# A Mamba-2 mixer with cross-attention and feed-forward on eight cores: the scans of two pairs of heads back to back

## The chip, the cores and the metric

The kernel runs on the 8 cores of one Trainium2 chip, each on its own 8 of the 64 sequences; no data goes between cores. The metric is device time in microseconds of the slowest core, from one launch. Each core has TensorE (PE), VectorE (DVE), ScalarE (ACT), GpSimd (POOL) and SyncE (SP, which issues nearly all loads here), each with its own instruction stream; they meet at semaphores.

## The reference

`x` is 64 sequences of 64 tokens of width 256. Three blocks follow one another, each with a residual and a layer norm:

```python
x = _layernorm(x + mixer(x))        # 48 heads of 64 channels, state of 128, conv of 4 taps
x = _layernorm(x + xattn(x, ctx))   # 32 heads of 8, rotary positions
x = _layernorm(x + ffn(x))          # 704 hidden, integer weights
```

The change is in the mixer. Its core, per head:

```python
proj = rms(x) @ in_proj_w.T                  # -> z, xc, B, C, dt
xc = silu(causal_conv4(xc) + conv_b)         # taps over the tokens
h = exp(A * dt) * h + B_t * x_t              # the scan over 64 tokens
y_t = h . C_t + D * x_t
out = (rms(y) * silu(z)) @ out_proj_w.T
```

## The kernel before

A core holds T = 512 tokens in TILES = 4 tiles of 128 (two sequences in each). The 48 heads go in PAIRS = 24 pairs; a pair is 128 inner channels, one full partition axis. The scan is done in matrix form: within a sequence, y is the product of the tokens' activations with a 64 x 64 matrix of decays times B.C (`e_sb`), plus what the initial state gives.

One loop over k = 0..23 runs on each engine, in an order written out by hand. For pair k TensorE does, in this order:

- `gate_in(k)` (L503): six products of 512 columns in float32r, into bank 1 (`b_z`). It waits for `gate`, VectorE's yz(k-1), which reads that bank.
- `scan(k)` (L514): 16 small float32 products of 64 x 64 (32 instructions, each in two passes), xt(k) with e_sb(k), into the first 256 columns of banks 4 and 5 (`y_banks`). It waits for the tokens (`xt`, ScalarE), for the decay matrix (`m`, GpSimd L1534) and for y(k-1), which reads the same banks.
- `initial(k)` (L531): three products of 512 columns, float32r, into bank 2; waits for `ce(k-1)`.
- `to_tokens(k+1)` (L489): four float32 transposes of the convolved channels `acc` into bank 3 (`b_xt`); waits for the taps of that pair and for ScalarE to have read the tokens before.
- `conv_in(k+3)` (L448): six products of 512 columns into bank 0; waits for the taps of pair k+2.
- at k = 1, 5, 9, 13, 17 (`batch_after`), three `difference` products (L463), for the decays of pairs k+3 to k+5, into banks 3, 2 and the second 256 columns of banks 4 and 5 (`y_rest`). The fourth, of pair k+6, comes after `gate_in(k+1)`. The scan behind it waits for the first three decays (L518).
- `out_proj(k-1)` (L541): four products of 256 columns in float32, two passes each, 8 instructions, accumulating in banks 6 and 7.

ScalarE per pair: round_zh (L910), square (L1004), silu_z (L1008), round_wx (L904), tokens(k+1) (L998, the silu that fills `xt`), conv(k+3) (L926). Where a batch is due: a table load (L1057), three decays (L919), and in the next turn the fourth decay and a table load back (L1026). VectorE per pair: rest_zh(k+1) (L1245), ce (L1273), y (L1279), yz (L1287), now and then weights of the last block (L1293 after yz of pairs 8, 10, 12 and 14; L1263 twice after yz of pairs 15, 17 and 21), then taps(k+3) (L1237 three times, L1241). At pairs 2 to 5 a rotation of keys follows (L1226). GpSimd per pair: rest_wx(k+5) (L1510, waits for ScalarE's L904), in every fourth turn dd (L1521), gd(k+2) (L1526), the decay matrix m(k+2) (L1534), ssq(k-1) (L1597). SP's queue in turn k: loads of zr, wx, at odd k eb, and wo, which waits for out_proj(k-1).

`xt`, `yz` and `y` have two buffers each (k % 2), `acc` three.

Of the kernel before, what the change touches and what calls it, by code (L numbers as in the profile page):

```python
# [23 lines left out]
SEQS, S, D = 64, 64, 256  # L24
T = SEQS * S // CORES
TILES = T // P
# [4 lines left out]
HEADS, HP, N = 48, 64, 128  # L31
INNER = HEADS * HP
PAIRS = HEADS // 2
# [9 lines left out]
BATCH = 4  # L43
E_RING = 2 * BATCH
LN_EXP, SILU = "natural_log_exp_and_others", "silu_and_others"
BATCH_AT = 1

# [65 lines left out]
def program(nc, d, out):  # L113
    ctx = ExitStack()
    with ctx:
# [59 lines left out]
        xt = sb("xt", [P, 2, TILES, P])  # L175
# [101 lines left out]
        y_rest = y_banks[:, :, TILES * S:2 * TILES * S]  # L277
        diff_banks = [bank[i] for i in (4, 5, 6, 7)]
# [154 lines left out]
        def _(pe):  # L433
# [29 lines left out]
            def difference(k):  # L463

                if k < BATCH:
                    if k == 0:
                        pe.wait_ge(s["sta_in"], 16 * 4)
                        pe.wait_ge(s["mask"], 2)
                elif k % BATCH == 0:
                    pe.wait_ge(s["xt"], k - BATCH + BATCH_AT + 2)  # L470
                elif k % BATCH == 1:
                    pe.wait_ge(s["ce"], k - 1 - BATCH + BATCH_AT + 1)
                elif k % BATCH == 2:
                    pe.wait_ge(s["y"], k - 2 - BATCH + BATCH_AT + 1)
                else:
                    pe.wait_ge(s["decay"], k - 2)
# [12 lines left out]
            def to_tokens(k):  # L489
# [6 lines left out]
                if k >= 2 and len(batch_after(k - 2)):  # L496
                    pe.wait_ge(s["decay"], batch_after(k - 2).stop)
# [16 lines left out]
            def scan(k):  # L514
# [3 lines left out]
                if k >= 1 and len(batch_after(k - 1)):  # L518
                    pe.wait_ge(s["decay"], batch_after(k - 1).stop - 1)
                if k >= 1:  # L520
                    pe.wait_ge(s["y"], k)
                else:
                    pe.wait_ge(s["decay"], BATCH)
                for t in range(TILES):
                    for b, h in ((0, 0), (1, 1), (0, 1), (1, 0)):
                        r = slice(b * S, (b + 1) * S)
                        last = pe.matmul(y_banks[h * HP:(h + 1) * HP, b, t * S:(t + 1) * S],  # L527
# [115 lines left out]
            for k in range(PAIRS):  # L643
# [4 lines left out]
                scan(k)  # L648
                if k:
                    initial(k)  # L650
                if k + 1 < PAIRS:
                    to_tokens(k + 1)
# [6 lines left out]
                if k >= 1:  # L659
                    out_proj(k - 1)  # L660
# [238 lines left out]
        def _(act):  # L899
# [120 lines left out]
            for k in range(PAIRS):  # L1020
# [25 lines left out]
                if k + 1 < PAIRS:  # L1046
                    tokens(k + 1)
                if len(batch_after(k)):
                    round_zh(k + 2)
# [110 lines left out]
        def _(dve):  # L1160
# [105 lines left out]
            for k in range(PAIRS):  # L1266
# [8 lines left out]
                if k == 0:  # L1275
                    dve.wait_ge(s["p_in"], 1)
                if k >= 2:
                    dve.wait_ge(s["sq"], k - 1)
                dve.tensor_tensor(y[:, k % 2].rearrange("p (t b s) -> p t b s", b=2, s=S),  # L1279
                                  y_banks[:, :, 0:TILES * S].rearrange("p b (t s) -> p t b s", s=S),  # L1280
# [496 lines left out]
```

## Time and profile before

| | us |
|---|---|
| median of 3 runs | 284.67 |
| lowest and highest | 265.71, 285.09 |
| profiled execution | 266.25 |
| its span, slowest core (core 2) | 264.5 |
| spans of the eight cores | 260.4 to 264.5 |

The loop over pairs runs from about 30 to 184 us of the span. Of the rest, the front (norms, B, C, dt, first pairs) takes 30 us and the attention and feed-forward blocks the last 80. In a timeline, a row gives the start in us, the duration, the engine, the line, the operation, the tiles and how many instructions are merged in it; in brackets stands the engine's idle time before it and what ended it. A matmul's duration is longer than the time until the next can start, so starts are what to subtract. L437 is the helper `products`: `xh,zh` is gate_in, `xh,wx` conv_in, `ch,zh` initial.

### The profile page before, as it was taken

How to read it: one execution, taken by the hardware profiler on the slowest of the kernel's cores; microseconds unless marked ns; L12 is line 12 of the kernel's file. 1: busy time of each engine (PE TensorE's matmuls, PEld its weight loads, DVE VectorE, ACT ScalarE, POOL GpSimd, SP SyncE). 2: the span in 40 equal slices, each digit the busy share in tenths (PEclk: the TensorE clock that was granted, in tenths of full speed). 3: DMA queues.
4: the chain of work that ended last, by engine and by line, in shares of the span. 5: the costliest groups of instructions: out<-in, count | busy, mean ns of one | idle time of the engine just before them, and what ended most of it. 6: DMA issues, size and time to landing. Idle time of an engine off the chain costs nothing.

```text
span 264.5 us, 6171 instructions; the slowest of 8 cores (260.4 to 264.5 us)
## 1 busy us (share of the span) xinstructions
PE 249.9 (95%) x2289; PEld 204.3 (77%) x2289; DVE 207.9 (79%) x359; ACT 161.3 (61%) x320; POOL 178.0 (67%) x181
## 2 busy tenths in 40 slices
PE   8599889999999999999999999999988999998992
PEld 8587568888887788888888878887865787887991
DVE  0489986899889978897898979994699949546474
ACT  4666977645874688558855794443338687734440
POOL 3586991899999856996599959997446873400011
PEclk9999999999999999999999999999999779999998
DMA  6862899765726463425251414100000000000002
GB/s 134 230 179 70 133 169 208 213 146 158 214 79 191 122 169 125 133 76 152 69 156 48 135 48 137 37 2 0 1 2 0 2 2 2 4 0 2 1 0 79
DMA packets 19111, 24.02 MB, mean 91 GB/s; under 512 B 3922, under 2 KB 16182, under 8 KB 19082
## 3 DMA queue, kind: packets, MB, share of 16 engines
q1 hardware_dynamic: 18378, 22.94, 33.3%
q10 hardware_dynamic: 704, 0.69, 1.2%
q8 instruction: 18, 0.29, 0.5%
q14 instruction: 11, 0.09, 0.1%
HBM read 22.80 MB, written 0.82 MB: 89 GB/s over the span
## 4 chain that ended last, share of the span: by engine, by line
PE 69%; DVE 14%; ACT 4%; issue 4%; POOL 3%; DMA 3%; SPq 1%; POOLq 0%; ACTq 0%; DVEq 0%
PE psum L437 33%; PE psum L548 13%; PE psum L527 5%; PE psum L500 3%; PE psum L808 3%; PE psum L793 3%; DMA wx_raw<-wx 3%; DVE acc L1237 3%; PE psum L757 2%; PE psum L780 2%; PE psum L826 2%; POOL edge L1566 1%; DVE raw_d L1263 1%; PE psum L483 1%; DVE y L1279 1%
## 5 line engine op out<-in xcount | busy, mean ns | idle before, releaser
L1237 DVE SCALAR_TENSOR_TENSOR acc<-psum,par,acc 128x504 f32<-128x504 f32 (+2 forms) x72 | 52.8, 733 | 7.5 <-ACT acc L926 4.7
L548 PE MATMUL psum<-wo_raw,yz 128*128 128x256 f32 x192 | 45.6, 379 | 0.0
L548 PEld LDWEIGHTS psum<-wo_raw,yz 128*128 128x128 f32 x192 | 35.7, 189 | 5.0
L437 PE MATMUL psum<-xh,zh 128*128 128x512 f32 x96 | 37.8, 435 | 0.8 <-DVE yz L1287 0.8
L437 PE MATMUL psum<-xh,wx 128*128 128x512 f32 x96 | 35.9, 415 | 0.2 <-DVE acc L1241 0.2
L1534 POOL TENSOR_TENSOR e_sb<-e_sb,gd 128x512 f32<-128x512 f32 x24 | 32.8, 1368 | 1.8
L1510 POOL TENSOR_TENSOR wx<-wx_raw,wx 128x256 fp32r<-128x256 f32 x24 | 18.0, 754 | 22.9 <-ACT wx L904 22.6
L1506 POOL TENSOR_TENSOR rl<-rl,mhalf 128x1 f32<-128x1 f32 (+2 forms) x9 | 5.5, 615 | 41.1 <-DVE rl L1335 41.1
L1526 POOL TENSOR_TENSOR gd<-g_sb,dd 128x512 f32<-128x512 f32 x24 | 32.1, 1338 | 0.5
L1597 POOL TENSOR_TENSOR ssq<-ssq,sq 128x512 f32<-128x512 f32 x22 | 30.5, 1386 | 0.5 <-ACT sq L1004 0.5
L1008 ACT ACTIVATE psum<-psum 128x512 f32<-128x512 f32 x24 | 14.0, 582 | 23.0 <-PE psum L437 23.0
L926 ACT ACTIVATE acc<-psum,par 128x512 f32<-128x512 f32 x24 | 18.6, 776 | 12.2 <-PE psum L437 12.2
L1273 DVE TENSOR_TENSOR ce<-psum,eb 128x512 f32<-128x512 f32 x24 | 16.4, 685 | 11.0 <-PE psum L437 10.9
L998 ACT ACTIVATE xt<-psum 128x512 f32<-128x512 f32 x24 | 14.3, 594 | 14.6 <-PE psum L500 14.5
L437 PEld LDWEIGHTS psum<-xh,zh 128*128 128x128 f32 x96 | 18.0, 188 | 5.9 <-issue 2.1
L437 PEld LDWEIGHTS psum<-xh,wx 128*128 128x128 f32 x96 | 18.0, 188 | 4.3 <-issue 0.6
L437 PE MATMUL psum<-ch,zh 128*128 128x512 f32 x48 | 21.3, 444 | 0.0
L527 PEld LDWEIGHTS psum<-e_sb,xt 64*64 64x64 f32 x768 | 13.4, 134 | 9.2 <-issue 8.5
L1287 DVE SCALAR_TENSOR_TENSOR yz<-y,par,psum 128x512 f32<-128x512 f32 x24 | 17.9, 748 | 1.5 <-ACT psum L1008 0.7
L1245 DVE TENSOR_TENSOR zh<-zr_raw,zh 128x384 fp32r<-128x384 f32 x24 | 19.0, 791 | 0.1
L437 PE MATMUL psum<-xl,zh 128*128 128x512 f32 x48 | 18.8, 391 | 0.0
L437 PE MATMUL psum<-xl,wx 128*128 128x512 f32 x48 | 18.8, 391 | 0.0
(199 smaller groups left out, 615.1 us busy)
## 6 DMA issues: line engine op xcount, KB each, us to landing
eb<-ec_rows SPq DMA_DIRECT2D x24, 256.0 KB, 4.2
zr_raw<-zr SPq DMA_DIRECT2D x24, 192.0 KB, 3.6
wx_raw<-wx SPq DMA_DIRECT2D x24, 128.0 KB, 4.7
wo_raw<-wo SPq DMA_DIRECT2D x24, 128.0 KB, 2.5
raw<-f_w SPq DMA_DIRECT2D x4, 352.0 KB, 3.8
raw_d<-f_wd SPq DMA_DIRECT2D x3, 256.0 KB, 3.3
out<-xo SPq DMA_DIRECT2D x4, 128.0 KB, 1.8
aux_raw<-aux_w ACTq DMA_DIRECT2D x1, 320.0 KB, 5.4
```

What stands on the lines that cost most here:

```text
L437: last = pe.matmul(into, lhs, rhs, start=i == 0, stop=i == len(parts) - 1)
L527: last = pe.matmul(y_banks[h * HP:(h + 1) * HP, b, t * S:(t + 1) * S], xt[r, k % 2, t, h * HP:(h + 1) * HP], e_sb[r, k % E_RING, h, t], st ...
L548: last = pe.matmul(b_o[t // 2][:, t % 2 * D:(t % 2 + 1) * D], yz[:, k % 2, t * P:(t + 1) * P], wo_raw[:, k % O_RAW], start=k == 0 and t % ...
L926: act.activation(acc[:, k % PRE], x_bank(k), ACT.Identity, scale=par[:, k, C_W + TAPS - 1:C_W + TAPS], bias=par[:, k, C_CB:C_CB + 1]).then ...
L1237: dve.scalar_tensor_tensor(a3[:, :, j:S], x3[:, :, 0:S - j], par[:, k, TAPS - 1 - j:TAPS - j], a3[:, :, j:S], ALU.mult, ALU.add).then_inc( ...
L1245: dve.tensor_tensor(zh[:, k % 2, 1], zr_raw[:, k % Z_RAW], zh[:, k % 2, 0].bitcast(F32), ALU.subtract).then_inc(s["zh_lo"], 1)
L1273: dve.tensor_tensor(ce[:], b_init, eb[:, k // 2 % 2, k % 2], ALU.mult).then_inc(s["ce"], 1)
L1287: dve.scalar_tensor_tensor(yz[:, k % 2], y[:, k % 2], par[:, k, C_IW:C_IW + 1], b_z, ALU.mult, ALU.mult).then_inc(s["gate"], 1)
L1510: pool.tensor_tensor(wx[:, k % X_SPLIT, 1], wx_raw[:, k % X_RAW], wx[:, k % X_SPLIT, 0].bitcast(F32), ALU.subtract).then_inc(s["wx_lo"], 1)
L1526: pool.tensor_tensor(gd[:, k % 2], spread(g_sb[:], 1, 2), spread(dd[:, k % BATCH], 2, TILES), ALU.add).then_inc(s["gd"], 1)
L1534: pool.tensor_tensor(e_sb[:, k % E_RING], e_sb[:, k % E_RING], gd[:, k % 2], ALU.mult).then_inc(s["m"], 1)
L1597: pool.tensor_tensor(ssq[:], ssq[:], sq[:, k % 2], ALU.add).then_inc(s["ssq"], 1)
```

## The change

From pair 2 on (`TWIN_FROM`), TensorE runs scan(k) and scan(k+1) back to back at even k, and none at odd k. For that both pairs' tokens are transposed at the odd pair before: to_tokens(k+1), out_proj(k-1), to_tokens(k+2), then conv_in(k+3). Pair 1, whose own scan stays single, does this too. At even k from 2 on there is no to_tokens, and out_proj stays at the end. Odd pairs' scans write the second 256 columns of banks 4 and 5 (`y_half`). Only the first scan of two waits for y and for the decays of a batch. VectorE's y(k) waits for both scans of an even k. ScalarE does tokens for two pairs at odd k, with round_zh between them where a batch follows. The order of conv, table load and decays on ScalarE, of GpSimd and of SP is unchanged.

```diff
+        def y_half(k):
+            return y_banks[:, :, k % 2 * TILES * S:(k % 2 + 1) * TILES * S]
+        def scans_of(k):
+            if k < TWIN_FROM:
+                return (k,)
+            return (k, k + 1) if k % 2 == 0 else ()
+        def tokens_after(k):
+            if k + 1 < TWIN_FROM:
+                return (k + 1,)
+            return (k + 1, k + 2) if k % 2 == 1 and k + 1 < PAIRS else ()
 ...
                 elif k % BATCH == 0:
-                    pe.wait_ge(s["xt"], k - BATCH + BATCH_AT + 2)
+                    pe.wait_ge(s["xt"], k - BATCH + BATCH_AT + 3)
 ...
-                if k >= 2 and len(batch_after(k - 2)):
-                    pe.wait_ge(s["decay"], batch_after(k - 2).stop)
+                if k >= 3 and len(batch_after(k - 3)):
+                    pe.wait_ge(s["decay"], batch_after(k - 3).stop)
 ...
-            def scan(k):
+            def scan(k, first):
                 pe.wait_ge(s["xt"], k + 1)
                 pe.wait_ge(s["m"], k + 1)
-                if k >= 1 and len(batch_after(k - 1)):
-                    pe.wait_ge(s["decay"], batch_after(k - 1).stop - 1)
-                if k >= 1:
-                    pe.wait_ge(s["y"], k)
-                else:
-                    pe.wait_ge(s["decay"], BATCH)
+                if k == first:
+                    if k >= 1 and len(batch_after(k - 1)):
+                        pe.wait_ge(s["decay"], batch_after(k - 1).stop - 1)
+                    if k >= 1:
+                        pe.wait_ge(s["y"], k)
+                    else:
+                        pe.wait_ge(s["decay"], BATCH)
 ...
-                scan(k)
+                for i in scans_of(k):
+                    scan(i, k)
                 if k:
                     initial(k)
-                if k + 1 < PAIRS:
+                if len(tokens_after(k)) == 2:
+                    to_tokens(k + 1)
+                    out_proj(k - 1)
+                    to_tokens(k + 2)
+                elif len(tokens_after(k)) == 1:
                     to_tokens(k + 1)
 ...
-                if k >= 1:
+                if k >= 1 and len(tokens_after(k)) != 2:
                     out_proj(k - 1)
 ...
-                if k + 1 < PAIRS:
-                    tokens(k + 1)
-                if len(batch_after(k)):
-                    round_zh(k + 2)
+                for n, i in enumerate(tokens_after(k)):
+                    if n == 1 and len(batch_after(k)):
+                        round_zh(k + 2)
+                    tokens(i)
 ...
-                if k == 0:
-                    dve.wait_ge(s["p_in"], 1)
+                dve.wait_ge(s["p_in"], k + len(scans_of(k)) if scans_of(k) else k + 1)
```

## Rows read from the trace of the kernel before

**Rows 1.** The page: span, busy time of each engine, the chain by engine.
```profile
span 264.5 us, 6171 instructions; the slowest of 8 cores (260.4 to 264.5 us)
PE 249.9 (95%) x2289; PEld 204.3 (77%) x2289; DVE 207.9 (79%) x359; ACT 161.3 (61%) x320; POOL 178.0 (67%) x181
...
PE 69%; DVE 14%; ACT 4%; issue 4%; POOL 3%; DMA 3%; SPq 1%; POOLq 0%; ACTq 0%; DVEq 0%
```

**Rows 2.** Timeline of TensorE, pairs 8 to 10: start us, us, engine, line.
```profile
85.31 0.60 PE L500 MATMUL psum<-ident,acc 128*128 128x128 f32 x4
85.67 0.48 PE L437 MATMUL psum<-xh,wx 128*128 128x512 f32 x1
...
87.14 1.89 PE L548 MATMUL psum<-wo_raw,yz 128*128 128x256 f32 x8
...
90.35 0.69 PE L527 MATMUL psum<-e_sb,xt 64*64 64x64 f32 x32
90.98 0.50 PE L437 MATMUL psum<-ch,zh 128*128 128x512 f32 x1
91.31 0.40 PE L437 MATMUL psum<-cl,zh 128*128 128x512 f32 x1
91.55 0.39 PE L437 MATMUL psum<-ch,zh 128*128 128x512 f32 x1
...
93.83 0.63 PE L483 MATMUL psum<-dmv,sta 84*128 84x512 f32 x2
...
94.52 1.89 PE L548 MATMUL psum<-wo_raw,yz 128*128 128x256 f32 x8
96.06 0.58 PE L437 MATMUL psum<-xh,zh 128*128 128x512 f32 x1
...
97.63 0.40 PE L483 MATMUL psum<-dmv,sta 84*128 84x512 f32 x1
97.96 0.69 PE L527 MATMUL psum<-e_sb,xt 64*64 64x64 f32 x32
```

**Rows 3.** Timeline of TensorE: scans of pairs 3, 5 and 21.
```profile
50.04 0.69 PE L527 MATMUL psum<-e_sb,xt 64*64 64x64 f32 x32
...
62.97 0.69 PE L527 MATMUL psum<-e_sb,xt 64*64 64x64 f32 x32
...
170.97 0.69 PE L527 MATMUL psum<-e_sb,xt 64*64 64x64 f32 x32
```

**Rows 4.** Timeline of ScalarE around the batch of pair 9.
```profile
94.03 0.78 ACT L926 ACTIVATE acc<-psum,par 128x512 f32<-128x512 f32 x1 [0.60 <-PE psum L437]
94.82 1.28 ACT L1057 ACT_TABLE_LOAD   x1
96.12 1.58 ACT L919 ACTIVATE e_sb<-psum 128x512 f32<-128x512 f32 x3
...
98.07 0.60 ACT L919 ACTIVATE e_sb<-psum 128x512 f32<-128x512 f32 x1 [0.37 <-PE psum L483]
```

**Rows 5.** Timeline of GpSimd behind that batch.
```profile
101.51 0.73 POOL L1510 TENSOR_TENSOR wx<-wx_raw,wx 128x256 fp32r<-128x256 f32 x1 [5.06 <-ACT wx L904]
...
110.27 1.28 POOL L1534 TENSOR_TENSOR e_sb<-e_sb,gd 128x512 f32<-128x512 f32 x1
```

**Rows 6.** Timeline of VectorE, one pair; then the line L1245: ns min/median/max.
```profile
156.74 2.27 DVE L1237 SCALAR_TENSOR_TENSOR acc<-psum,par,acc 128x504 f32<-128x504 f32 x3 [1.20 <-ACT acc L926]
...
160.00 0.68 DVE L1273 TENSOR_TENSOR ce<-psum,eb 128x512 f32<-128x512 f32 x1
...
161.44 0.75 DVE L1287 SCALAR_TENSOR_TENSOR yz<-y,par,psum 128x512 f32<-128x512 f32 x1
...
L1245 DVE TENSOR_TENSOR zh<-zr_raw,zh x23: 544/553/1698, 29.4 to 178.1; 128x384 fp32r<-128x384 f32 x23
```

**Rows 7.** Groups by line: VectorE's weights of the last block (busy us, mean ns).
```profile
L1263 DVE SCALAR_TENSOR_TENSOR raw_d<-raw_d,sd 128x256 f32<-128x256 int32 x6 | 7.2, 1244 | 0.0
...
L1293 DVE SCALAR_TENSOR_TENSOR wl<-raw,wh 128x704 fp32r<-128x704 int32 x4 | 4.8, 1195 | 0.0
```

More of the change, by code:

```diff
@@ L46 @@
 BATCH_AT = 1
+TWIN_FROM = 2
 C_W, C_CB, C_IW, C_CS, C_N = 0, 4, 5, 6, 9
@@ L526, in scan @@
                         r = slice(b * S, (b + 1) * S)
-                        last = pe.matmul(y_banks[h * HP:(h + 1) * HP, b, t * S:(t + 1) * S],
+                        last = pe.matmul(y_half(k)[h * HP:(h + 1) * HP, b, t * S:(t + 1) * S],
                                          xt[r, k % 2, t, h * HP:(h + 1) * HP], e_sb[r, k % E_RING, h, t], start=True, stop=True)
@@ L1279, in _ @@
                 dve.tensor_tensor(y[:, k % 2].rearrange("p (t b s) -> p t b s", b=2, s=S),
-                                  y_banks[:, :, 0:TILES * S].rearrange("p b (t s) -> p t b s", s=S),
+                                  y_half(k).rearrange("p b (t s) -> p t b s", s=S),
                                   ce[:].rearrange("p (t b s) -> p t b s", b=2, s=S), ALU.add).then_inc(s["y"], 1)
```

## The prediction

> **What bounds the kernel now.** I read the page's busy shares first: TensorE is busy 95% of a span of 264.5 us, VectorE 79%, GpSimd 67%, ScalarE 61%, and the chain that ended last is TensorE for 69% and VectorE for 14% [rows 1]. The profiled execution took 266.25 us, 1.75 more than its span. The median of the runs shown (284.67) is far above it, but the lowest of them is 265.71, so I reckon against the profiled execution, and mean a run like it. Then I read TensorE's timeline through the loop over pairs. In a pair without extras its groups follow each other with no gap longer than a few tenths of a microsecond [rows 2]. From scan(3) to scan(21), the nine couples of pairs that the change regroups, it is 120.93 us, or 13.44 a couple; scan(3) to scan(5), two bare pairs, is 12.93 [rows 3], and the rest is above all the four decay differences made in every other couple. So TensorE's own order is the limit, and the other engines matter only if they come late at a place that the new order moves.
>
> **What the new order saves on TensorE.** Its costs are differences of start times, all in [rows 2]. Like products of 512 columns start 0.23 apart (91.55 - 91.31 is 0.24). Six of them are 1.40. After an out_proj a gate takes 1.57 (96.06 to 97.63), so leaving the float32 products costs 0.17; after the four transposes a conv_in takes 1.47 (85.67 to 87.14), so leaving those costs 0.07. A scan is entered 0.10 late (97.63 to 97.96 is 0.33), lasts 0.63 (90.35 to 90.98) and makes the next product start 0.33 instead of 0.23 later. Initial is 0.80 behind a scan, 0.70 otherwise; to_tokens 0.36; out_proj 1.54. A bare couple is now: odd pair 1.57 + 0.70 + 0.43 + 1.54 + 0.43 + 1.40 = 6.07, even pair 1.40 + 0.10 + 2 x 0.63 + 0.80 + 1.40 + 1.54 = 6.50. How out_proj passes into a transpose is not in the trace; between nothing and the 0.17 I take 0.03, since both are float32. So 12.6 against 12.93: 0.33 saved a couple, 3.6 in the eleven couples. That is the whole gain, 1.4%.
>
> **What it uncovers: the decays.** At k = 1, 5, 9, 13, 17 TensorE makes three differences after conv_in(k+3), and the scan of k+1 waits at L519 until ScalarE has turned all three into decays. Before, out_proj(k-1) stood in between. ScalarE, in its order: conv, a table load, three decays. With conv_in's last product issued at 93.83, conv starts at 94.03, the load at 94.82, the decays at 96.12 and they end at 97.70 [rows 4], so 3.87 behind conv_in. The scan started at 97.96, 4.13 behind: the cover was just long enough, by 0.26 at most. Now TensorE arrives after differences 0.69 (93.83 to 94.52), gate 1.40 and the fourth difference with the scan's entry 0.33, 2.42 in all; the decays need 3.87 and some 0.06 to be seen, so it waits 1.5 us. Queued behind that wait are both scans, initial(k+1), conv_in and out_proj, and VectorE waits for initial. That couple lasts 6.1 + 3.93 + 1.26 + 0.80 + 1.40 + 1.54 = 15.03. Four of them (5, 9, 13, 17) are 60.1. The load counts 1.30 in this, from 94.82 to the first decay at 96.12 [rows 4]. The Trainium skill (ScalarE: Activation LUTs, What ACT_TABLE_LOAD costs) adds a drain of about 1.38 us to every load, by which each wait would be 1.4 us longer and the sum 7 us higher; the trace does not agree, and the row goes into the sum.
>
> **What comes late next: GpSimd.** scan(k+1) now also runs a pair sooner, so m(k+1) (L1534) is due a pair sooner. GpSimd is in order, and rest_wx at the head of its turn waits for ScalarE's wx, which comes after the late decay and a second table load: decay at 98.07, GpSimd's wx at 101.51, 3.44 later [rows 4, 5]. From there the decay matrix of the second next pair starts at 110.27 and takes 1.28, 10.04 in all, with no gap. In the new order, counted from gate(9): the decays end at 9.97, wx is at 13.4, m(13) done at 23.45. TensorE comes to the double scan at 15.03 + 6.1 + 1.5 = 22.6, so it waits 0.8. The couple behind a batch is then 23.5 + 5.0 - 15.03 = 13.5 instead of 12.6. That holds for couples 3, 7, 11, 15; at 19 no wx is left (k + 5 is past the last pair), GpSimd is 1.4 earlier and the wait is gone.
>
> **VectorE.** taps(k+3) of an odd pair now wait for a conv_in that stands behind out_proj. From taps to the next pair's ce is 3.26 (156.74 to 160.00), from ce to the end of yz 2.19 [rows 6]. Gate(k) at 0: conv_in ends 6.1, taps start 7.1, ce at 10.4, yz 12.6, gate(k+2) can start at 12.7. TensorE comes at 12.6, so in couple 19 it is 12.7. The bounds: L1245 takes 0.54 to 1.70 [rows 6], so this chain gives 12.6 (nothing waits) to 13.9. Its median is 0.55, so I take the row of 3.26. The Trainium skill (SBUF — State Buffer, Who interferes with whom) says that a VectorE instruction with two SBUF inputs is held up by a GpSimd one that reads SBUF; L1245 is such a one, its longest against its median agree with that, and by that rule every couple in which GpSimd does not pause could be up to 1.15 longer. Extra work: L1293 (1.2, after even pairs 8 to 14) starts about when the odd pair's gate does; with 3.26 and 2.19 behind it that pair's yz ends 6.4 after the gate (less 0.3 of overlap), 0.4 after gate(k+1) would start, which falls under GpSimd's wait. At pair 15 L1263 follows (two of 1.24): taps(18) start at 8.9 and take 2.7; conv_in(19), due at 23.45 - 15.03 + 1.26 + 0.80 = 10.5, waits 1.2 for them, and 1.40 and 1.54 later couple 15 is at 14.6 [rows 7]. At 17 the wait for the decays covers it, at 21 there are no taps. Key ropes add 0.2 at 3.
>
> **The other edits** cost nothing: y_half gives odd pairs the second half of both banks, so y(k) has no new partner; to_tokens(k+2) waits for the tokens before it, under the 1.54 of out_proj; round_zh, moved between two tokens on ScalarE, lies there too (without that cover 0.5 at five places). SP's queue gets out_proj(k-1) done sooner at odd pairs, so load_wo and the loads behind it go earlier, never later than a pair before their use; no new DMA is issued.
>
> **The sum.** 60.1 + 13.7 + 13.5 + 13.5 + 14.6 + 12.7 = 128.1 against 120.93: +7.2. Pairs 1 and 2: the 1.5 us wait, less 0.33 saved and some 0.5 that TensorE waited there before (estimate): +0.7. Behind pair 21: pair 23 has no scan of its own, 0.8, but gate(22) and gate(23) wait for yz with less cover: -0.7 (estimate). 266.25 + 7.2 = 273.4; I say 273.
>
> **Rivals.**
> - *As reckoned*, 273 (its own range 270.5 to 275.5): chance 0.50.
> - *Not slower.* Only the wait for the decays costs; GpSimd and VectorE, idle for parts of each batch, catch up and no later wait shows. The five other couples are at 12.6: 60.1 + 63.0 = 123.1, +2.2, so 268.4, within 2%. For it: GpSimd idles 5.06 us ahead of its wx [rows 5]. Against: that idle time is before the late wx, not after. It decides if m(k+2) ends less than 7.6 us after gate(k). Chance 0.27.
> - *VectorE becomes the bound in all couples*, its long L1245 falling into taps-to-ce (13.9 for a bare couple, and yz late behind extras): some 3 more, 276. Chance 0.18.
> - *The table load holds ScalarE twice as long*, now that TensorE waits for what comes behind it: 1.28 more before the first decay, five times, so 6.4 more, 279.4. Against it: the first decay followed the load at once [rows 4]. Chance 0.03. That a load is followed by a drain about as long as itself is the rule of the Trainium skill named above.
> - *Faster*: switches cost TensorE far more than their starts show. It would take 12.7 us in eleven couples, 1.2 each, beyond the 0.33 that I take, to bring the sum from 273.4 to 2% under 266.25. Chance 0.02: the starts leave no place for it [rows 2].
>
> **The numbers.** Predicted 273. Range 268 to 277, from the lower case to the VectorE case; within it about 8 of 10. Slower by over 2% (above 271.6; about what a measurement of this kernel can tell from no change) takes most of the first case, the third and the fourth: 0.65. Within 2%: 0.33. Faster by over 2%: 0.02.
>
> **What would show it.** In the profile after: TensorE waits of 1.5 us before the scans of pairs 2 (about 1), 6, 10, 14 and 18, released by ScalarE's L919; waits of under 1 us before those of 4, 8, 12 and 16, released by GpSimd's L1534; one before conv_in(19), by VectorE's taps; 11 instead of 23 entries into scans from pair 2; a bare couple without waits of 12.6. The forecast is wrong if the decays end before the scan is due, or if the waits behind GpSimd are missing (then 268 to 270), or if waits for yz stand at every even gate (276).

## The result, and the profile after

The changed kernel takes 280.18 us (median of 5 runs) against 267.09 for the kernel before (5 runs): ratio 1.049, 95% interval 1.044 to 1.055, slower. The forecast was 273 with a range of 268 to 277. So the direction was right, but 280 lies outside the range, and the size forecast, +7 us, is about half of the +13 measured. Some of the medians contain disturbed runs; the ratios leave these out, and a ratio is what I compare.

The page of the changed kernel, against [rows 1]:

```profile
span 278.2 us, 6172 instructions; the slowest of 8 cores (273.6 to 278.2 us)
PE 249.5 (90%) x2289; PEld 204.5 (74%) x2289; DVE 208.3 (75%) x359; ACT 161.5 (58%) x320; POOL 174.7 (63%) x181
...
PEclk9899999999999999999998899999999979999999
...
PE 52%; DVE 24%; ACT 8%; DMA 6%; issue 5%; SPq 2%; POOL 1%; POOLq 0%; DVEq 0%; ACTq 0%
```

TensorE does the same work as before (249.5 us busy against 249.9) in a span 13.7 us longer. Its share of the chain fell from 69% to 52%; VectorE's rose from 14 to 24, ScalarE's from 4 to 8. In the strip of the clock (the third line, 40 slices of 7 us) the slices from 146 to 160 us show 8.

The groups of waits of the same core (engine, tile and line; released by; us in total, times, longest):

```profile
PE psum L454 <- DVE yz L1309: 4.0, 7, 1.3
PE psum L500 <- ACT e_sb L942: 3.5, 5, 0.7
PE psum L454 <- DVE acc L1264: 3.5, 5, 1.8
PE psum L545 <- ACT e_sb L942: 3.4, 5, 0.7
```

L454 is now `products`, L500 the differences, L545 the scan, L942 the decay, L1264 the last step of the taps. TensorE waits five times for the decays in two parts (3.5 + 3.4 = 6.9 us). The waits for yz and for taps are 7.5 more. The kernel before has 1.0 of these two, and none for a decay in its loop:

```profile
PE psum L437 <- DVE yz L1287: 0.8, 3, 0.4
...
PE psum L437 <- DVE acc L1241: 0.2, 1, 0.2
```

Lengths of the couples, from gate(odd) to the next odd gate, as differences of starts in TensorE's timeline (us). Couples 5, 9, 13, 17 carry the four differences of a batch. For every kernel it is the core that its profile shows, the slowest; in it the clock dropped in couple 15 of the changed kernel and couple 17 of b_out_early, of which more below.

| couple | 3 | 5 | 7 | 9 | 11 | 13 | 15 | 17 | 19 | sum |
|---|---|---|---|---|---|---|---|---|---|---|
| before | 12.93 | 13.99 | 13.39 | 14.07 | 12.92 | 13.88 | 12.93 | 13.88 | 12.93 | 120.9 |
| predicted | 13.7 | 15.03 | 13.5 | 15.03 | 13.5 | 15.03 | 14.6 | 15.03 | 12.7 | 128.1 |
| after | 14.70 | 15.09 | 14.21 | 15.07 | 14.07 | 15.08 | 16.45 | 15.18 | 13.80 | 133.7 |
| b_out_early | 14.79 | 15.41 | 14.24 | 15.42 | 14.25 | 15.46 | 14.49 | 17.02 | 13.46 | 134.5 |
| a_short_ssq | 15.13 | 15.06 | 12.97 | 15.16 | 12.97 | 15.15 | 14.19 | 15.18 | 13.04 | 128.9 |
| a_three_mended | 13.50 | 14.15 | 12.97 | 14.23 | 12.96 | 14.28 | 13.06 | 14.15 | 13.94 | 123.2 |

The batch couples are as predicted, 60.4 against 60.1. The bare ones are 73.2 against 68.0, and nearly all of what was missing from the forecast is there. The rest of the 13.7: gate(1) comes 1.5 later (VectorE waited 1.7 us there for the first load of eb, 0.8 to 1.9 in four of the eight cores and not at all in the others; nothing is reordered ahead of it), pair 1 takes 0.9 more, the tail behind gate(21) 0.2 less, and the blocks after the mixer 1.2 less.

TensorE through the batch of pair 5 (timeline: start us, us, engine, line; in brackets the idle time and its releaser):

```profile
68.06 1.89 PE L566 MATMUL psum<-wo_raw,yz 128*128 128x256 f32 x8
69.79 0.60 PE L517 MATMUL psum<-ident,acc 128*128 128x128 f32 x4
...
71.62 0.63 PE L500 MATMUL psum<-dmv,sta 84*128 84x512 f32 x2
...
74.56 0.50 PE L500 MATMUL psum<-dmv,sta 84*128 84x512 f32 x1 [0.71 <-ACT e_sb L942]
75.74 1.16 PE L545 MATMUL psum<-e_sb,xt 64*64 64x64 f32 x64 [0.68 <-ACT e_sb L942]
76.83 0.50 PE L454 MATMUL psum<-ch,zh 128*128 128x512 f32 x1
```

ScalarE beside it:

```profile
72.62 1.28 ACT L1080 ACT_TABLE_LOAD   x1
73.91 2.06 ACT L942 ACTIVATE e_sb<-psum 128x512 f32<-128x512 f32 x4
```

The wait is there, 0.71 + 0.68 = 1.39 against the 1.5 predicted, in two parts: the fourth difference waits first (it writes the bank of the first, which a decay still reads), then the scan. The scan starts 4.12 behind conv_in's end (75.74 - 71.62; predicted 3.93), and two scans take 1.09 (predicted 1.26): two sizes off by nearly 0.2 that cancel. The first decay follows the table load at once (72.62 + 1.28 = 73.90, decay at 73.91), as in [rows 4].

Then a bare couple, VectorE first, then GpSimd, pair 7 to 8:

```profile
87.83 2.27 DVE L1260 SCALAR_TENSOR_TENSOR acc<-psum,par,acc 128x504 f32<-128x504 f32 x3 [1.92 <-ACT acc L949]
90.14 0.76 DVE L1264 TENSOR_TENSOR acc<-acc,edges 128x24 f32<-128x24 f32 x1
90.83 1.69 DVE L1268 TENSOR_TENSOR zh<-zr_raw,zh 128x384 fp32r<-128x384 f32 x1
92.44 0.68 DVE L1296 TENSOR_TENSOR ce<-psum,eb 128x512 f32<-128x512 f32 x1
93.88 0.75 DVE L1309 SCALAR_TENSOR_TENSOR yz<-y,par,psum 128x512 f32<-128x512 f32 x1
```

```profile
87.65 1.29 POOL L1556 TENSOR_TENSOR e_sb<-e_sb,gd 128x512 f32<-128x512 f32 x1
88.90 1.28 POOL L1619 TENSOR_TENSOR ssq<-ssq,sq 128x512 f32<-128x512 f32 x1
90.13 0.73 POOL L1532 TENSOR_TENSOR wx<-wx_raw,wx 128x256 fp32r<-128x256 f32 x1
90.82 1.28 POOL L1548 TENSOR_TENSOR gd<-g_sb,dd 128x512 f32<-128x512 f32 x1
```

GpSimd has no pause here. L1264 and L1268, which read two tiles from SBUF, each start 0.01 us after one of its operations and end only when that one is over, L1264 just behind wx (90.86) and L1268 0.42 behind gd (92.10): 0.76 and 1.69, where L1268 alone takes 0.55. From taps to ce it is 92.44 - 87.83 = 4.61, not 3.26 as in [rows 6]; yz ends at 94.63 and gate(9) starts at 94.77, released by it (0.37 of waiting). The prediction took one row of 3.26 for all bare couples. It is not a row in which GpSimd stood still: in the kernel before GpSimd works there without a pause too, and its ssq starts together with VectorE's L1245, which takes its 0.55 while ssq takes 1.71:

```profile
155.11 0.73 POOL L1510 TENSOR_TENSOR wx<-wx_raw,wx 128x256 fp32r<-128x256 f32 x1 [3.59 <-ACT wx L904]
...
159.53 1.71 POOL L1597 TENSOR_TENSOR ssq<-ssq,sq 128x512 f32<-128x512 f32 x1
```

In couples 3, 7, 11, 15 and 19 of the changed kernel the interval is 5.13 (with the key rope in it), 4.61, 4.49, 3.57 and 3.81.

Core 0 of the same execution makes the same couple in 13.02 in place of 14.21. VectorE and GpSimd there:

```profile
87.01 2.27 DVE L1260 SCALAR_TENSOR_TENSOR acc<-psum,par,acc 128x504 f32<-128x504 f32 x3 [1.90 <-ACT acc L949]
89.32 0.18 DVE L1264 TENSOR_TENSOR acc<-acc,edges 128x24 f32<-128x24 f32 x1
89.42 1.10 DVE L1268 TENSOR_TENSOR zh<-zr_raw,zh 128x384 fp32r<-128x384 f32 x1
90.44 0.68 DVE L1296 TENSOR_TENSOR ce<-psum,eb 128x512 f32<-128x512 f32 x1
```

```profile
89.34 0.76 POOL L1532 TENSOR_TENSOR wx<-wx_raw,wx 128x256 fp32r<-128x256 f32 x1
90.06 1.61 POOL L1548 TENSOR_TENSOR gd<-g_sb,dd 128x512 f32<-128x512 f32 x1
```

L1264 begins 0.02 ahead of GpSimd's wx (89.32 against 89.34), takes 0.18, and L1268 waits only for wx to end (1.10). In core 3 it begins 0.01 behind (90.14 against 90.13), takes 0.76, and L1268 then falls behind gd too. Taps to ce is 3.43 in core 0 and 4.61 in core 3: 0.03 us of phase stands against 1.2. The other cores of this execution agree: in core 6 L1264 starts 0.02 ahead of wx and the couple takes 13.01; in cores 2, 4, 5 and 7 it starts 0.01 to 0.08 behind and the couple takes 14.13 to 14.24; in core 1 it starts 0.53 behind, when wx is nearly over, and the couple takes 12.98.

### The profile page after: what moved, and what is told of

The parts are those of the page before. It is cut to its first block, busy times and chain, and to the rows that moved or that the text cites. A ratio compares the mean times of both kernels' runs of the same rounds, so it can differ in the third digit from the quotient of the medians.

```text
span 278.2 us, 6172 instructions; the slowest of 8 cores (273.6 to 278.2 us)
## 1 busy us (share of the span) xinstructions
PE 249.5 (90%) x2289; PEld 204.5 (74%) x2289; DVE 208.3 (75%) x359; ACT 161.5 (58%) x320; POOL 174.7 (63%) x181
## 4 chain that ended last, share of the span: by engine, by line
PE 52%; DVE 24%; ACT 8%; DMA 6%; issue 5%; SPq 2%; POOL 1%; POOLq 0%; DVEq 0%; ACTq 0%
PE psum L454 23%; PE psum L566 10%; DVE acc L1260 6%; ACT e_sb L942 3%; PE psum L517 3%; PE psum L545 3%; PE psum L831 3%; DMA wx_raw<-wx 2%; DMA eb<-ec_rows 2%; ACT L1080 2%; PE psum L816 2%; DVE yz L1309 2%; PE psum L780 2%; DVE y L1301 2%; PE psum L803 2%
## 5 line engine op out<-in xcount | busy, mean ns | idle before, releaser
L1260 DVE SCALAR_TENSOR_TENSOR acc<-psum,par,acc 128x504 f32<-128x504 f32 (+2 forms) x72 | 52.8, 733 | 14.5 <-ACT acc L949 12.6
L566 PE MATMUL psum<-wo_raw,yz 128*128 128x256 f32 x192 | 46.5, 385 | 0.0
L454 PE MATMUL psum<-xh,zh 128*128 128x512 f32 x96 | 35.6, 412 | 4.0 <-DVE yz L1309 4.0
L454 PE MATMUL psum<-xh,wx 128*128 128x512 f32 x96 | 36.1, 417 | 3.5 <-DVE acc L1264 3.5
L1548 POOL TENSOR_TENSOR gd<-g_sb,dd 128x512 f32<-128x512 f32 x24 | 33.6, 1401 | 0.5
L1556 POOL TENSOR_TENSOR e_sb<-e_sb,gd 128x512 f32<-128x512 f32 x24 | 32.2, 1340 | 1.8
L1619 POOL TENSOR_TENSOR ssq<-ssq,sq 128x512 f32<-128x512 f32 x22 | 29.9, 1358 | 3.1 <-ACT sq L1027 3.1
L454 PEld LDWEIGHTS psum<-xh,zh 128*128 128x128 f32 x96 | 18.0, 188 | 10.3 <-issue 6.9
L454 PEld LDWEIGHTS psum<-xh,wx 128*128 128x128 f32 x96 | 18.3, 191 | 9.0 <-issue 4.0
L1021 ACT ACTIVATE xt<-psum 128x512 f32<-128x512 f32 x24 | 14.3, 598 | 15.9 <-PE psum L517 15.9
L1268 DVE TENSOR_TENSOR zh<-zr_raw,zh 128x384 fp32r<-128x384 f32 x24 | 20.1, 839 | 0.1
L454 PE MATMUL psum<-ch,zh 128*128 128x512 f32 x48 | 20.1, 419 | 0.0
L545 PEld LDWEIGHTS psum<-e_sb,xt 64*64 64x64 f32 x768 | 13.0, 134 | 8.7 <-issue 7.9
L454 PE MATMUL psum<-xl,wx 128*128 128x512 f32 x48 | 19.1, 398 | 0.0
L454 PE MATMUL psum<-xl,zh 128*128 128x512 f32 x48 | 18.8, 391 | 0.0
L545 PE MATMUL psum<-e_sb,xt 64*64 64x64 f32 x768 | 15.1, 222 | 4.0 <-ACT e_sb L942 3.4
```

The lines of the kernel that those rows point to most:

```text
L454: last = pe.matmul(into, lhs, rhs, start=i == 0, stop=i == len(parts) - 1)
L545: last = pe.matmul(y_half(k)[h * HP:(h + 1) * HP, b, t * S:(t + 1) * S], xt[r, k % 2, t, h * HP:(h + 1) * HP], e_sb[r, k % E_RING, h, t], ...
L566: last = pe.matmul(b_o[t // 2][:, t % 2 * D:(t % 2 + 1) * D], yz[:, k % 2, t * P:(t + 1) * P], wo_raw[:, k % O_RAW], start=k == 0 and t % ...
L1021: act.activation(xt[:, k % 2], b_xt.rearrange("p (t c) -> p t c", c=P), ACT.Silu).then_inc(s["xt"], 1)
L1260: dve.scalar_tensor_tensor(a3[:, :, j:S], x3[:, :, 0:S - j], par[:, k, TAPS - 1 - j:TAPS - j], a3[:, :, j:S], ALU.mult, ALU.add).then_inc( ...
L1268: dve.tensor_tensor(zh[:, k % 2, 1], zr_raw[:, k % Z_RAW], zh[:, k % 2, 0].bitcast(F32), ALU.subtract).then_inc(s["zh_lo"], 1)
```

## Experiments

The theory: all of the loss comes from the place of the projection. The projection (a) no longer covers the decays, and (b) puts the taps later, so that VectorE's chain from taps to yz, lengthened by a GpSimd that the late decays have left without pauses, sets the bare couples. Rivals: the double scans themselves cost time; GpSimd's decay matrix is late; ScalarE's order alone is at fault. A ratio is to the kernel before; the last column is the distance to the changed kernel, (ratio - 1.0492) x 267 us. The interval of the changed kernel alone is 1.4 us to either side, and a_matrix_first and a_wd13 rest on two runs each and have intervals that overlap with it: -2.5 and -1.2 are not clear of noise, and what these two show is in their couples.

| kernel | ratio, interval | us from changed |
|---|---|---|
| b_out_early | 1.056 (1.051 to 1.061) | +1.7 |
| a_out_last | 1.003 (0.999 to 1.007) | -12.4 |
| a_short_decays | 1.020 (1.014 to 1.026) | -7.8 |
| a_table_first | 1.032 (1.026 to 1.037) | -4.6 |
| a_short_ssq | 1.030 (1.026 to 1.033) | -5.3 |
| a_matrix_first | 1.040 (1.033 to 1.047) | -2.5 |
| a_wd13 | 1.045 (1.040 to 1.049) | -1.2 |
| a_three_mended | 1.011 (1.007 to 1.014) | -10.2 |
| a_out_last_tuned | 1.005 (1.002 to 1.008) | -11.8 |
| a_out_last_mild | 1.016 (1.012 to 1.019) | -9.0 |
| b_short_decays | 0.997 (0.994 to 1.000) | |
| b_short_ssq | 1.002 (0.999 to 1.005) | |

**b_out_early: the kernel before with the projection moved, and nothing else.**

```diff
                 if k + 1 < PAIRS:
                     to_tokens(k + 1)
+                if k % 2 == 1 and k + 1 < PAIRS:
+                    out_proj(k - 1)
                 if k + PRE < PAIRS:
                     conv_in(k + PRE)
 ...
-                if k >= 1:
+                if k >= 1 and not (k % 2 == 1 and k + 1 < PAIRS):
                     out_proj(k - 1)
```

Expected:

> The kernel before with one part of the change alone: at odd pairs 1 to 21 out_proj(k-1) runs ahead of conv_in(k+3), not behind it; single scans and single to_tokens stay. Theory (the cover of the decays is what was given away, and taps come later): five waits of about 1.3 us before the scans of pairs 2, 6, 10, 14 and 18, and smaller ones behind late taps at the other couples, so 6 to 11 us slower than before, most of the change's loss, with no gain from scans. Rival (the double scan or the double to_tokens makes the loss): within 2 us of before.

Measured: 1.056, some 15 us slower: the whole loss and a little more, and more than the 6 to 11 expected. The waits of the batches have the size expected (1.37), but the bare couples are 0.5 to 1.9 longer than before, and in most cores a batch couple took 17.0 to 17.3 (here 17 with 17.02, at a mean granted clock of 0.91 from 153 to 172 us) where others took 15.4 to 15.6. The move by itself brings the waits, in the same two parts:

```profile
73.22 0.51 PE L483 MATMUL psum<-dmv,sta 84*128 84x512 f32 x1 [0.70 <-ACT e_sb L921]
74.40 0.69 PE L527 MATMUL psum<-e_sb,xt 64*64 64x64 f32 x32 [0.67 <-ACT e_sb L921]
```

Against it the double scans are worth 0.34 in a batch couple (15.08 instead of 15.42), the 0.33 of the prediction, and less in couples 7 and 11 (14.21 and 14.07 against 14.24 and 14.25), where VectorE sets the end. So with the projection in its new place the double scans cost no time of their own.

**a_out_last: the changed kernel with its double scans, but the projection at the end of every turn.** The tokens of pair k+1 are transposed ahead of initial(k), those of k+2 behind it; ScalarE takes tokens(k+1) ahead of silu_z.

```diff
+                if len(tokens_after(k)) == 2:
+                    to_tokens(k + 1)
                 if k:
                     initial(k)
                 if len(tokens_after(k)) == 2:
-                    to_tokens(k + 1)
-                    out_proj(k - 1)
                     to_tokens(k + 2)
 ...
-                if k >= 1 and len(tokens_after(k)) != 2:
+                if k >= 1:
                     out_proj(k - 1)
```

Expected:

> The changed kernel with its double scans, but out_proj(k-1) at the end of odd pairs too, behind the differences; the two to_tokens of odd pairs stand before and behind initial(k), and ScalarE does tokens(k+1) ahead of silu_z(k). Theory (only the place of out_proj costs; the double scans save 0.3 us a couple): no waits for decays, taps as early as before, a bare couple of 12.6 to 12.9 and one with a batch of 13.6 to 13.9, in all 0 to 3 us faster than before. Rival (double scans or double transposes cost by themselves): 3 us or more slower than before.

Measured 1.003: no difference from before that can be told, so neither the gain of 0 to 3 us that was expected nor the rival's 3 us of loss. With the projection back in its place the waits for the decays are gone. But the bare couples take 13.2 to 13.7, not 12.6 to 12.9, and the batch couples 13.8 and 14.5: the nine couples are 123.6 to 123.7 us in all eight cores, against 120.2 to 121.0 in the kernel before, which has more outside of them (pair 1 took 14.4 here and 15.0 to 15.2 in six cores before). So of the 12.7 that the nine couples lost, about 10 go with the place of the projection, and some 2.7 stay with the double scans' order. In place of the old waits stand three waits for the taps (2.1 us) and four of a scan for GpSimd's decay matrix (1.8 us); one of the first:

```profile
93.14 0.66 PE L517 MATMUL psum<-ident,acc 128*128 128x128 f32 x4 [0.81 <-DVE acc L1266]
```

**a_short_decays and its control b_short_decays.** From pair 8 on the first three decays of a batch take 64 of 512 columns, and the rest of those matrices is left out.

```diff
-                act.activation(e, diff_bank(k), ACT.Exp).then_inc(s["decay"], 1)
+                d_in = diff_bank(k)
+                if k >= E_RING and k % BATCH == 2:
+                    e, d_in = e[:, :, 0:S // 2], d_in[:, :, 0:S // 2]
+                elif k >= E_RING and k % BATCH < 3:
+                    e, d_in = e[:, 0:S], d_in[:, 0:S]
+                act.activation(e, d_in, ACT.Exp).then_inc(s["decay"], 1)
```

> The changed kernel with the three decays of a batch (L942) cut from 512 to 64 columns from pair 8 on (the rest of each decay matrix isn't made). They take some 0.7 us instead of 1.6. Theory (TensorE waits for the third decay at four of these batches): four waits 0.8 to 0.9 us shorter, 3 to 3.6 us faster than the change. Rival (the waits run beside something else that ends as late, as a later wx on GpSimd or late taps): under 1 us.

> Control for a_short_decays: the same shortened activations of the decays (one input in eight from pair 8 on, the rest of those matrices left out), in the kernel before. There the decays of a batch end under the output projection, so if the saving of the short decays in the changed kernel is the wait that the lost projection laid bare, this kernel stays where the kernel before is, 266 to 266.5 us, ratio 0.996 to 1.002. A rival: the decays hold the kernel in a general way (ScalarE late for the tokens and the convolution's lines at batch pairs), then it gains 1 to 3 us.

Measured -7.8 us, over twice the 3 to 3.6 expected, while the same cut does nothing measurable to the kernel before (0.997, interval up to 1.000). The batch couples (13.96, 14.51, 13.94, 13.94) are 1.1, 0.6, 1.1 and 1.2 shorter, 4.1 in all, a little over what was expected. The other half came from the bare ones. Couple 15 has 13.80 in place of 16.45, of which 1.65 is a drop of the clock (see a_wd13) that did not come here, in any core, and the rest the wait for the taps, which is gone. Couples 7 and 11 have 13.28 and 13.43, with 3.32 and 3.82 from taps to ce in place of 4.61 and 4.49. That is not because GpSimd stands less in the way: it works from 77.86 to 94.09 without a pause here too, and VectorE's rest_zh has a mean of 834 ns over the kernel, against 839. Only the phase of the two differs in those couples. And with the decays out of the way the second scan does wait for GpSimd's decay matrix, in couples 7, 11 and 15 (0.57, 0.57 and 0.97):

```profile
87.39 0.69 PE L545 MATMUL psum<-e_sb,xt 64*64 64x64 f32 x32 [0.57 <-POOL e_sb L1561]
...
142.95 0.69 PE L545 MATMUL psum<-e_sb,xt 64*64 64x64 f32 x32 [0.97 <-POOL e_sb L1561]
```

**a_table_first: the table load ahead of the convolution's activation.**

```diff
+                if len(batch_after(k)):
+                    act.preload_act_table_set(LN_EXP)
                 if k + PRE < PAIRS:
                     conv(k + PRE)
 ...
                 if len(batch_after(k)):
-                    act.preload_act_table_set(LN_EXP)
```

> The changed kernel with ScalarE's table load of a batch put ahead of its conv(k+3), where ScalarE stands idle for about 0.8 us. Theory: the decays end 0.8 us sooner at five batches, TensorE's waits before the double scans shrink from 1.4 to 0.6, 3 to 4 us faster than the change; the conv comes 0.5 later and that is covered by what is left of the wait. Rival (a later conv holds VectorE's taps, and they the next conv_in, by as much): no gain.

Measured -4.6, somewhat more than the 3 to 4 expected: the batch couples take 14.16 to 14.30, 0.9 less each, so 3.6 in four and some more in pair 1. The remaining wait is one of 0.67 before the scan. The bare couples 7 and 11 stay at 14.23 and 14.06, so ScalarE's order is not what holds them. (Couple 15 was 17.84 in its slowest core, with a drop of the clock, and 14.78 to 14.82 in three others.)

**a_short_ssq and its control b_short_ssq: is it GpSimd?** GpSimd's sum of squares takes 8 columns in place of 512, so the mean square is wrong, and GpSimd has 1.1 us less to do in each turn.

```diff
-                    pool.tensor_tensor(ssq[:], ssq[:], sq[:, k % 2], ALU.add).then_inc(s["ssq"], 1)
+                    pool.tensor_tensor(ssq[:, 0:8], ssq[:, 0:8], sq[:, k % 2, 0:8], ALU.add).then_inc(s["ssq"], 1)
```

> The changed kernel with GpSimd's sum of squares (L1619) on 8 of 512 columns from pair 1 on, so the mean square of y is not the right one. GpSimd works 1.1 us less per pair. Theory (in couples without a batch VectorE's L1264 and L1268 stand behind GpSimd's reads, 4.5 us from taps to ce and not 3.3, and gate(k+2) comes that much later): L1268's mean falls from 839 to under 650 ns, bare couples from 14.1 to some 13.3, 3 to 5 us faster than the change. Rival (the late conv_in alone makes the bare couples long): under 1.5 us.

> Control for a_short_ssq: GpSimd adds 8 columns of the squares in place of 512 (the mean square is left wrong) in the kernel before. If GpSimd without pauses costs time only where the double scans have shortened the bare couples, nothing changes here: ratio 0.995 to 1.001. If GpSimd holds VectorE's operations with two SBUF inputs up in a way that reaches TensorE in the kernel before too, bare couples fall below their 12.93 us and the time by 1 us or more.

Measured -5.3, all of it in bare couples: 7 and 11 fall to 12.97 and 19 to 13.04 (3.1 us together), 15 to 14.19, of which 1.65 is the drop of the clock that did not come there, and the batch couples stay at 15.06 to 15.18. The mean of L1268 falls to 692 ns and not under 650. VectorE in couple 7:

```profile
86.17 2.27 DVE L1260 SCALAR_TENSOR_TENSOR acc<-psum,par,acc 128x504 f32<-128x504 f32 x3 [1.89 <-ACT acc L949]
...
88.66 0.55 DVE L1268 TENSOR_TENSOR zh<-zr_raw,zh 128x384 fp32r<-128x384 f32 x1
89.13 0.68 DVE L1296 TENSOR_TENSOR ce<-psum,eb 128x512 f32<-128x512 f32 x1
```

Taps to ce is 2.96 in place of 4.61. In the kernel before the same cut changes nothing that can be told in the time (1.002). The couples there are as before but for couple 15, which rises from 12.93 to 14.36 (14.34 to 14.39 in all eight cores): less work on GpSimd can lengthen a couple too. The cause of that stays open.

**a_matrix_first: GpSimd's decay matrix ahead of its rounding of wx.** GpSimd has as much to do as before, in another order.

```diff
+                if k + 2 < PAIRS:
+                    decay_matrix(k + 2)
                 if k + W_AHEAD < PAIRS:
                     rest_wx(k + W_AHEAD)
-                if k + 2 < PAIRS:
-                    decay_matrix(k + 2)
```

> The changed kernel with GpSimd's decay matrix (L1556) ahead of rest_wx (L1532) in each turn, so that it does not wait for ScalarE's late wx behind a batch. Theory of the prediction (GpSimd is late with m(k+2) by 0.8 us at four couples): 3 us faster than the change. What the trace of the change suggests instead: only the second scan needs m(k+2), waits 0.3 us, and the couple is bound by VectorE: 1 us or less, by that wait alone; more, up to 3 us, only if VectorE's instructions no longer meet a GpSimd that works without pause.

Measured -2.5, with couples 3, 7 and 11 at 13.66, 12.97 and 12.98 (in the slowest core couple 15 was 16.93, the clock again): the last case of the expectation, VectorE no longer held. VectorE and GpSimd in couple 7:

```profile
85.49 2.27 DVE L1260 SCALAR_TENSOR_TENSOR acc<-psum,par,acc 128x504 f32<-128x504 f32 x3 [2.46 <-ACT acc L949]
...
87.97 0.55 DVE L1268 TENSOR_TENSOR zh<-zr_raw,zh 128x384 fp32r<-128x384 f32 x1
88.44 0.68 DVE L1296 TENSOR_TENSOR ce<-psum,eb 128x512 f32<-128x512 f32 x1
```

```profile
87.28 0.73 POOL L1532 TENSOR_TENSOR wx<-wx_raw,wx 128x256 fp32r<-128x256 f32 x1 [0.67 <-ACT wx L927]
87.97 1.72 POOL L1619 TENSOR_TENSOR ssq<-ssq,sq 128x512 f32<-128x512 f32 x1
```

GpSimd now pauses 0.67 and starts its next operations differently against VectorE. L1268 and ssq start together at 87.97: this time VectorE takes its usual 0.55, and ssq takes 1.72 in place of 1.28. So it is not a matter of how much GpSimd does in the couple, but of who starts first. This move also takes away the lateness of m(k+2), so it does not split (b) by itself; the after row does: m(k+2) ends at 88.94 (87.65 + 1.29) and the next product starts at 89.70, so at most 0.3 of the 1.3 us by which couple 7 exceeds the 12.93 of a bare couple before is GpSimd's lateness.

**a_wd13: VectorE's first pair of L1286 at pair 13 in place of 15.**

```diff
-W_AT, WD_AT, WD_PIECES = (7, 9, 11, 13), (15, 17, 21), 3
+W_AT, WD_AT, WD_PIECES = (7, 9, 11, 13), (13, 17, 21), 3
```

ScalarE's and GpSimd's part of these weights (L1064, L1640) goes by the same list and moves with it.

> The changed kernel with the first two of VectorE's L1286 (weights of the last block, 2 x 1.24 us) taken after pair 13, where TensorE waits for the decays anyway, and not after pair 15. Theory (they make taps(18) late, TensorE waits 1.8 us before conv_in(19), and that idle time is what drops the granted clock in the slowest cores): couple 15 falls from 16.5 to about 14 in the slowest core and 13 stays at 15.1; 1 to 2.5 us faster than the change. Rival (the clock drops there for a cause outside the couple): under 1 us, and the drop stays.

Measured -1.2. Couple 15 goes from 16.45 to 14.06 in the core shown, and couple 13 stays at 15.08, under the wait for the decays. What it removed is this, in the changed kernel (TensorE in core 3 and in core 2, then busy time in the window 148 to 160, where the number behind the five engines' is the granted clock):

```profile
150.82 0.47 PE L454 MATMUL psum<-xh,wx 128*128 128x512 f32 x1 [1.79 <-DVE acc L1264]
...
153.04 2.75 PE L566 MATMUL psum<-wo_raw,yz 128*128 128x256 f32 x8
155.44 0.58 PE L454 MATMUL psum<-xh,zh 128*128 128x512 f32 x1
```

Core 2 at the same place:

```profile
150.56 0.47 PE L454 MATMUL psum<-xh,wx 128*128 128x512 f32 x1 [1.77 <-DVE acc L1264]
```

The windows, core 2 and then core 3:

```profile
148.00:160.00 12.00, 10.23 (x49) 8.34 (x49) 11.60 (x17) 4.47 (x9) 8.80 (x9) 1.00 0.38 107
...
148.00:160.00 12.00, 10.21 (x50) 8.10 (x41) 9.96 (x16) 4.10 (x8) 7.25 (x7) 0.86 0.28 73
```

After a wait of 1.79 us for the taps, the projection takes 2.40 in place of 1.54. The mean granted clock of the window is 0.86 in cores 1, 3, 5 and 7 (part of it at 1.2 GHz, the rest at 2.4) and 1.00 in the other four. The wait was 1.77 to 1.80 in six of the eight cores, three with the drop and three without, 2.53 in core 7 and 1.45 in core 6. Core 2 waited 1.77 at the same place and kept its clock; its couple 15 is 14.80. So of core 3's 16.45 the drop is 1.65. It can come at other waits too: couple 5 of core 1 took 16.64 and couple 13 of core 6 16.64, against 15.1 elsewhere.

**a_three_mended: table load first, matrix first and L1286 at 13, together.**

> The changed kernel with three moves at once, each tried alone: the table load ahead of the convolution's activations at batch pairs (about -5 us alone), GpSimd's decay matrix ahead of its rounding of the x weights (-2.4 alone), and VectorE's weight decay lines at pairs 13, 17, 21 (-1.2 alone). If the three waits are separate, their savings add: 280 - 5 - 2.4 - 1.2 = 271 to 272 us, ratio 1.02. If they overlap (the same TensorE wait ended by one after the other), 273 to 275. By either it stays slower than before, because some 0.6 us of each batch's wait is the decays themselves, behind a projection that no longer covers them.

Measured -10.2, a ratio of 1.011 where 1.02 was expected, and 1.9 more than the 8.3 that the three give one by one (4.6 + 2.5 + 1.2); by the intervals of these differences that is within the noise. Two of those alone still had a couple 15 of 16.9 and 17.8 in their slowest core, with a drop of the clock; here it is 13.06. It is still slower than before by 1.1% (interval 0.7 to 1.4): the batch couples stay at 14.15 to 14.28 with one wait before the scan, and the bare couples 7 and 11 at 12.97 and 12.96, not 12.6, with a wait of 0.21 for the taps; 3 and 19 are still 13.50 and 13.94.

```profile
71.26 1.16 PE L545 MATMUL psum<-e_sb,xt 64*64 64x64 f32 x64 [0.68 <-ACT e_sb L942]
...
86.03 0.47 PE L454 MATMUL psum<-xh,wx 128*128 128x512 f32 x1 [0.21 <-DVE acc L1265]
```

**a_out_last_tuned and a_out_last_mild: looking for one that beats both.** Both are a_out_last with the matrix first and VectorE's L1315 a pair later, at 9, 11, 13 and 15; the first has L1286 at pairs 17, 19, 21, the second leaves it at 15, 17, 21.

> a_out_last (double scans, out_proj last) with the three waits that its trace still has taken away: GpSimd's decay matrix ahead of rest_wx, VectorE's L1315 (weights) after odd pairs 9 to 15 instead of even ones, L1286 after 17, 19 and 21. Theory: a bare couple comes to TensorE's own 12.6 to 12.9 and a batch to 13.6, 1 to 3 us faster than the kernel before. Rival (what the double scans save is given back to VectorE in any order): within 1 us of a_out_last.

> Double scans with the projection after the convolution's products in odd pairs too, as a_out_last, with GpSimd's decay matrix first and VectorE's weight lines of L1315 one pair later, but the weight decay lines left at pairs 15, 17, 21. In the version with those at 17, 19, 21 couple 19 took 14.2 us in place of 12.9 to 13.2 and the couples 7, 11, 15 took 12.8 to 13.0. If those lines were what spoiled couple 19, this one is 1 to 1.3 us faster than that: 265.8 to 266.8 us, ratio 0.998 to 1.002. It beats the kernel before only if the batch couples also fall below 14.0; nothing here does that.

Measured 1.005 and 1.016. The first came out as its rival had it, within 1 us of a_out_last; the second missed. In the first the bare couples 7, 11 and 15 came down to 13.00, 12.79 and 12.81, and the batch couples 9 and 13 from 14.5 to 14.3, but couple 5 rose from 13.77 to 14.16 and couple 19 from 13.21 to 14.24. In the second, couple 19 was 13.3 as expected, but L1315 and L1286 now both fell on pair 15, which I had overlooked, and conv_in waited 2.43 to 2.46 us in all eight cores. What followed differs between cores, core 2 first and then core 7:

```profile
143.15 0.47 PE L454 MATMUL psum<-xh,wx 128*128 128x512 f32 x1 [2.44 <-DVE acc L1266]
...
144.91 3.25 PE L566 MATMUL psum<-wo_raw,yz 128*128 128x256 f32 x8
```

```profile
142.03 0.47 PE L454 MATMUL psum<-xh,wx 128*128 128x512 f32 x1 [2.44 <-DVE acc L1266]
...
143.49 1.89 PE L566 MATMUL psum<-wo_raw,yz 128*128 128x256 f32 x8
```

The same wait, but in core 2 the clock fell and couple 15 took 17.16, in core 7 it did not and took 15.50. So the drop itself costs 1.7 us there, on top of its wait. It came in five of the eight cores.

## Why the prediction missed, point by point

- *Double scans save 0.33 a couple.* Right in size where TensorE is the bound (0.34, b_out_early against changed). The terms behind it were off in opposite directions: two scans take 1.09, not 1.26, and the way from the projection into a transpose costs 0.19 (69.79 - 68.06 = 1.73 against 1.54), not 0.03.
- *The decays, 1.5 us five times.* Near enough: 1.39, and four couples of 60.4 against 60.1. b_out_early shows that the projection's place is the cause, and a_short_decays with its control that it is the decays' end.
- *GpSimd's m(k+2) is 0.8 late for both scans.* This step failed. The first of the two needs only m(k+1); the second waits about 0.3 us (88.27 to 89.70 is 1.43 for what takes 1.09 otherwise). I had counted the lateness from the double scan's start and left out that the first scan runs meanwhile. Where the decays no longer hold TensorE up (a_short_decays), the second scan does wait for this matrix, 0.57 to 0.97.
- *VectorE's taps to ce take 3.26, so a bare couple is set at 12.7.* This is the step that missed most. Bare couples 7 and 11 took 14.1 to 14.2 because that interval was 4.5 to 4.6, and 12.97 when it was 2.96 (a_short_ssq, a_matrix_first). My reason for the lower end was the median of L1245, 0.55, over the whole loop. But which duration it has depends on whether GpSimd has started just before it, and my own step before had just shown GpSimd without a pause in these couples. Under that condition a couple can come out at either end (12.98 to 14.24 for couple 7 in the eight cores), and I took the lower end alone: the 13.9 of a bare couple stood in the prediction only as a rival's bound (chance 0.18). The bare couples came out close to that rival, and a little above it.
- *Couple 15 waits 1.2 for the taps.* The wait was 1.79, which by itself gives 14.80 (core 2) against the 14.6 predicted; in four of eight cores the granted clock fell behind it, 1.65 more. Nothing of the clock was in the sum, as before's loop has it at 1.00 throughout.
- *Pairs 1 and 2 +0.7, the tail -0.7.* 0.9 and -0.2.
- *The table load* had no more than its 1.28 here either: the rival of a double-length load, 0.03, did not come about. A drain of about 1.38 us behind the load, which the Trainium skill (ScalarE: Activation LUTs, What ACT_TABLE_LOAD costs) counts, is not seen in this trace: the next activation starts 0.01 to 0.02 us after the loads shown.

In sum over the nine couples the prediction had +7.2 and it was +12.7. Of the 5.5 missing, 0.3 are in the batches, 1.8 in couple 15 (1.65 of it the clock), and 3.4 in couples 3, 7, 11 and 19. Of these four, a_short_ssq gives back 3.1 in 7, 11 and 19 (1.24 + 1.10 + 0.76); couple 3, with the key rope, it leaves at 15.13 to 15.16 in four cores and brings to 13.97 to 14.00 in the other four, and a_matrix_first has it at 13.64 to 13.92. (In the rival *Faster* the prediction's 12.7 us should be 12.5, 273.4 less 260.9; nothing rests on it.)

What stays open: whether it is the late decays that leave GpSimd without pauses (it has none in a_short_decays either, nor in [rows 6]'s stretch before), why the clock falls in some cores and not in others after the same wait, and whether the double scans can be had with all other waits gone. No version here beat the kernel before.

## What to carry to other kernels

A long piece of independent work between a producer and its consumer is cover, and moving it to save mode switches has to be priced as the whole latency of what it covered (here 4.1 us from conv_in's end to the scan) and not by TensorE's own costs. When two engines hold each other up and one of them works without a pause, one row or the median gives one phase of the two; the forecast needs both ends (here 3.0 to 4.6 from taps to ce), each with its chance, and two forecasts about neighbouring engines have to be carried into each other. And a heavy extra operation on a side engine (L1286) is best put in the turn that already has a wait, and never two in one turn.

## What was not expected of the hardware

Who starts first decides which engine is held. VectorE's L1268 starting 0.01 us after a GpSimd operation took 1.69 us (core 3); in core 0 it started 0.64 ahead of GpSimd's gd and took 1.10, all but the last 0.4 behind the wx that had started before it, and gd's 1.28 became 1.61; with both starting at the same time VectorE's took 0.55 and GpSimd's 1.28 became 1.72 (a_matrix_first). The Trainium skill (SBUF — State Buffer, Who interferes with whom) has it that issue order decides who blocks, and the trace agrees in both directions. What surprised was the leverage: with 0.03 us between two cores of one execution a couple differed by 1.2.

A wait of TensorE of 1.8 to 2.5 us was followed by a lower granted clock in some cores and not in others, at 1.65 us (changed kernel, core 3 against core 2) and 1.66 us (a_out_last_mild, core 2 against core 7).
